# Graph layers and a top-2 mixture of experts on one core: batch groups of 2, 3, 2, 1 instead of 3, 2, 2, 1, an earlier scatter of group 0, the residual kept in memory, 16-bit weight copies

## What was changed

`GROUPS` becomes [2, 3, 2, 1], and `LEAD` goes from 4 to 6, so the first combined quad stays in oct 12 (group 0 now has 6 octs, group 1 has 8, in octs 6 to 13). The scatters of group 0 (now 32) begin in the mask loop of batch 6 and go on in that of batch 7, ten in each; before, ten of batch 0 were issued in that of batch 7. The residual row `x1b` of each batch is stored to memory (`x1_d`) and loaded again for its quad, where ScalarE recomputed it from `xhat2` and the kept mean and deviation. ScalarE now normalises all four tiles of a quad (two before, VectorE the other two), and VectorE's last part of a quad moves to the next oct. The weight copies move the same bytes as 16-bit integers. The experts' numbers are read for two octs at a time.

```diff
-    GROUPS = [3, 2, 2, 1]
+    GROUPS = [2, 3, 2, 1]
-    LEAD = 4
+    LEAD = 6
     C0 = O0[1] + LEAD
+    x1_d = nc.dram_tensor("residual", (P, NT, H), f32).ap()
...
+            def keep_x1(b):
+                sp.wait_ge(dve_h, pair_no(1, b + 1, PAIRS - 1) + 1)
+                sp.dma_start(x1_d[:, b * T:(b + 1) * T, :], x1b[:]).then_inc(x1_kept, 16)
+            def x1_load(c):
+                wait(sp, dve_out, c - 1)
+                if c < 2:
+                    sp.wait_ge(x1_kept, 16 * NB)
+                sp.dma_start(uc[c % 2], x1_d[:, c * QT:(c + 1) * QT, :]).then_inc(x1_in[c % 2], 16)
...
+            early = [(b, n) for b in range(GROUPS[0]) for n in range(KSEL * T)]
+            def scatter_next(count):
+                for b, n in early[:count]:
+                    scatter(b, range(n, n + 1))
+                del early[:count]
             for b in range(NB):
-                if b == NB - 1:
-                    scatter(0, range(6))
+                if b >= NB - 2:
+                    scatter_next(6)
                 if b > 0:
                     layernorm1(b)
                 for p in range(PAIRS):
                     mask_odd(b, p, b % 2)
                     if b == 0 and p == 0:
                         layernorm1(0)
-                    if b == NB - 1:
-                        scatter(0, range(6 + p, 7 + p))
-            scatter(0, range(6 + PAIRS, KSEL * T))
-            for b in range(1, NB):
+                    if b >= NB - 2:
+                        scatter_next(1)
+            scatter_next(len(early))
+            for b in range(GROUPS[0], NB):
                 scatter(b, range(KSEL * T))
...
             def combine(c):            # ScalarE
-                wait(act, dve_out, c)
 -                for t in range(QT):
-                    nc.scalar.activation(uc[:, t, :], xhat2[...], ACT.Identity, scale=std2[...],
-                                         bias=mean2[...]).then_inc(act_x1c, 1)
                 rsqrt(mvc[:, :, 1], dve_varc, c + 1, lnc[:], rc0[:], act_lnc, act_rsc)
...
-                for t in range(ACT_NORMS):     # ACT_NORMS = 2
+                for t in range(QT):
...
-                V.tensor_copy(wc[:, r % OCT, :], pack[:, bass.ds(e, 1), 0:WCOLS].rearrange("p o c -> p (o c)"))\
-                    .then_inc(dve_wc, 1)
+                V.tensor_copy(wc16[:, r % OCT, :],
+                              pack16[:, bass.ds(e, 1), 0:2 * WCOLS].rearrange("p o c -> p (o c)")).then_inc(dve_wc, 1)
```

More of the change, by code:

```diff
@@ L68, in gnn_moe_kernel @@
         xhat2 = sb("xhat2", [P, NT, H])
-        mean2 = sb("mean2", [P, NT])
-        std2 = sb("std2", [P, NT])
         gates = sb("gates", [P, NT, KSEL])
@@ L167, in gnn_moe_kernel @@
         yc = xh1[:, 0:QT, :]
-        uc = xh1[:, QT:2 * QT, :]
+        uc = [xh1[:, QT:2 * QT, :], xb[:, 0:QT, :]]
         oc = h1[:, :, :].rearrange("p (u t) d -> p u t d", u=2)
@@ L205, in gnn_moe_kernel @@
         xh2_kept = sem("xh2_kept")
+        x1_kept = sem("x1_kept")
+        x1_in = [sem(f"x1_in{u}") for u in range(2)]
         pe_gate, dve_m1, pe_rank, dve_rank = sem("pe_gate"), sem("dve_m1"), sem("pe_rank"), sem("dve_rank")
@@ L218, in gnn_moe_kernel @@
         dve_varc, act_lnc, act_rsc = sem("dve_varc"), sem("act_lnc"), sem("act_rsc")
-        dve_rstdc, act_x1c, act_nc = sem("dve_rstdc"), sem("act_x1c"), sem("act_nc")
+        dve_rstdc, act_nc = sem("dve_rstdc"), sem("act_nc")
         act_gated = sem("act_gated")
@@ L257, in gnn_moe_kernel @@
         LAG = 2
-        ACT_NORMS = 2
         AHEAD = 3
@@ L296, in step_loads @@
                 copy_x(b)
+                if b > 2:
+                    keep_x1(b - 3)
                 for p in range(2):
@@ L324, in _ @@
                 step_loads(b, pieces[(b - 1) * per:b * per])
+            keep_x1(NB - 3)
             keep(NB - 3)
@@ L328, in _ @@
             sp.wait_ge(pool_mask, NB * PAIRS)
+            keep_x1(NB - 2)
             sp.dma_start(pack[:, :, 0:F], w1_d.rearrange("e h f -> h e f")).then_inc(pack_in, 16)
@@ L365, in oct_io @@
                     out_store(o - C0, u)
+                    x1_load(o - C0 + 2)
                 y_store(2 * o + 1, g, 1)
@@ L375, in _ @@
             keep(NB - 1)
+            keep_x1(NB - 1)
             for g in range(NG):
@@ L378, in _ @@
                 for o in range(start, end):
+                    if o == C0 - 2:
+                        x1_load(0)
+                        x1_load(1)
                     oct_io(o, g, o % 2 if o >= C0 else None)
@@ L385, in _ @@
                 out_store(c, c % 2)
+                if c + 2 < CQ:
+                    x1_load(c + 2)
             for u in range(2):
@@ L654, in experts_before @@
             def experts_before(s):
+                n = 2 * OCT if s < O0[NG] * OCT else LAG
                 return nc.values_load_multi_w_load_instructions(
-                    emap[0:1, bass.ds(s, OCT)], engines=(mybir.EngineType.PE,), min_val=0, max_val=E - 1,
+                    emap[0:1, bass.ds(s, n)], engines=(mybir.EngineType.PE,), min_val=0, max_val=E - 1,
                     skip_runtime_bounds_check_because="place_tiles() clamps them to 0..E-1")[1]
@@ L669, in down, with oct @@
                 m.then_inc(pe_y, 1)
-            def oct(o, first=False, last=False, early=False, tight=False):
-                ex = experts_before(o * OCT)
+            def oct(o, last=False, early=False, tight=False):
+                if o % 2 == 0:
+                    before[:] = experts_before(o * OCT)
+                ex = before[o % 2 * OCT:]
                 for r in range(OCT):
@@ L685, in oct @@
                     m.then_inc(pe_up, 1)
-                    if not (first and r < LAG):
+                    if s >= LAG:
                         down(s - LAG, (r - LAG) % OCT, ex[r])
@@ L700, in _ @@
             pe.wait_ge(dve_tiles, 1)
+            before = []
             for o in range(EARLY):
-                oct(o, first=o == 0, early=True)
+                oct(o, early=True)
             pe.wait_ge(dve_tiles, NG)
@@ L1041, in elu2 @@
                 wait(dve, act_xh2, (i - 1) * T)
+                wait(dve, x1_kept, (i - 1) * 16)
                 me.wait(n)
@@ L1049, in stats2 @@
                 ln_stats(1, lambda t: x1b[:, t, :], (2 * p, 2 * p + 1))
[L1051 to L1055, removed]
             def make_mask(b, p, parity):
@@ L1196, in step @@
                         low(1, i - 1, p - 1)
-                    if p == 2 and at > 1:
-                        keep_stats(i - 2)
                     if placing is not None and p < GROUPS[placing]:
@@ L1258, in _ @@
             ln_rstd(NB + 3, kinds(NB))
-            keep_stats(NB - 1)
             def routing(s):
@@ L1291, in routing @@
                     place_tiles(NG - 1)
+            wc16, pack16 = wc[:].bitcast(mybir.dt.int16), pack[:].bitcast(mybir.dt.int16)
             def copy_weights(s, r, e):
                 wait(dve, act_h, s - (OCT - 1))
-                V.tensor_copy(wc[:, r % OCT, :], pack[:, bass.ds(e, 1), 0:WCOLS].rearrange("p o c -> p (o c)"))\
-                    .then_inc(dve_wc, 1)
+                V.tensor_copy(wc16[:, r % OCT, :],
+                              pack16[:, bass.ds(e, 1), 0:2 * WCOLS].rearrange("p o c -> p (o c)")).then_inc(dve_wc, 1)
             def result(s, r, e):
@@ L1305, in result, with experts_of @@
                                 ALU.add).then_inc(dve_y, 1)
-            def experts_of(s, n=EPAD + AHEAD + OCT):
+            def experts_of(s, n=EPAD + AHEAD + 2 * OCT):
                 return nc.values_load_multi_w_load_instructions(
@@ L1335, in combine @@
                 if part == 4:
-                    dve.wait_ge(act_x1c, (c + 1) * QT)
-                    link(V.tensor_tensor(uc, uc, beta[:].unsqueeze(1).broadcast_to([P, QT, H]), ALU.add))
+                    dve.wait_ge(x1_in[u], (c // 2 + 1) * 16)
+                    link(V.tensor_tensor(uc[u], uc[u], beta[:].unsqueeze(1).broadcast_to([P, QT, H]), ALU.add))
                 if part == 5:
@@ L1342, in combine @@
                         .then_inc(dve_rstdc, 1)
[L1343 to L1347, removed]
                 if part == 7:
@@ L1353, in combine, with oct @@
                     wait(dve, o_out[u], (c - u) * 8)
-                    V.tensor_tensor(oc[:, u, :, :], yc, uc, ALU.add).then_inc(dve_out, 1)
-            def oct(o, first=False, quad=None, early=False):
-                ex = experts_of(o * OCT)
+                    V.tensor_tensor(oc[:, u, :, :], yc, uc[u], ALU.add).then_inc(dve_out, 1)
+            def oct(o, quad=None, early=False):
+                if o % 2 == 0:
+                    of_two[:] = experts_of(o * OCT)
+                ex = of_two[o % 2 * OCT:]
                 for r in range(OCT):
@@ L1370, in oct @@
                     if quad is not None:
-                        combine(*quad, r)
+                        c, u = quad
+                        if r == 0 and c > 0:
+                            combine(c - 1, 1 - u, 7)
```

(8 more changed lines are left out.)

## What the kernel has to compute

```python
def gnn(x, w_rel1, w_root1, b1, w_rel2, w_root2, b2, adj):
    masks = [(adj == 1) & (adj != 1), adj == 1]      # the first is empty
    deg = max(mask.sum(axis=2), 1)
    conv = x @ w_root + b + sum_r (mask_r^T x / deg_r) @ w_rel[r]
    h = elu(conv(x, layer 1)); h = elu(conv(h, layer 2))
    return h

def ffn(x, gate_w, gate_b, w1, b1, w2, b2, gamma, beta):   # 16 experts, 2 chosen, hidden 256
    logits = x @ gate_w + gate_b
    topk_w = softmax(top 2 of logits)
    h = relu(x @ w1[e] + b1[e]); expert_out = h @ w2[e] + b2[e]
    y = x + sum of topk_w * expert_out of the two chosen experts
    return layernorm(y) * gamma + beta

x = x + gnn(layernorm(x), ..., adj)
x = x + ffn(layernorm(x), ...)
```

## The kernel as it stood

| what | value |
|---|---|
| time, median of 3 runs | 595.51 us (594.45 to 597.09) |
| time of the profiled execution | 593.95 us |
| its span | 592.2 us |
| TensorE busy | 467.4 us (79%) |
| VectorE busy | 443.2 us (75%) |
| ScalarE busy | 342.9 us (58%) |
| GpSimd busy | 385.1 us (65%) |
| the 128 gathers (L447) | 131.2 us busy, 46.2 us idle before them, 45.9 of it "issue" |
| the 128 scatters (L437) | 125.9 us busy, 41.1 us idle before them, 37.7 of it "issue" |
| mean DMA rate | 189 GB/s |

### Profiler output for the unedited kernel

One profiled execution on the slowest core, in us unless ns is written; L12 is line 12 of the kernel. 1 busy time (PEld: TensorE's weight loads), 2 busy tenths in 40 slices (PEclk: granted clock), 3 DMA queues, 4 the chain that ended last, 5 costly groups with the idle time before them and its releaser, 6 DMA issues.

```text
span 592.2 us, 13199 instructions
## 1 busy us (share of the span) xinstructions
PE 467.4 (79%) x3793; PEld 447.0 (75%) x3793; DVE 443.2 (75%) x1816; ACT 342.9 (58%) x986; POOL 385.1 (65%) x364
## 2 busy tenths in 40 slices
PE   0487898999999977987949779999998998988000
PEld 0476898989998877977848779999988887878000
DVE  2554796989898989888766665554598988989664
ACT  1122436464554524344435356777899999999643
POOL 1865565555454466677777777777777777377770
PEclk9988999999999989999868699999999999999655
DMA  8597877787868681416935346666666667575321
GB/s 197 180 285 253 302 221 261 242 275 237 281 214 303 213 289 69 154 52 226 304 107 153 110 122 183 185 182 181 186 163 187 180 177 189 139 189 138 102 67 44
DMA packets 124117, 111.66 MB, mean 189 GB/s; under 512 B 8048, under 2 KB 110736, under 8 KB 123920
## 3 DMA queue, kind: packets, MB, share of 16 engines
q1 hardware_dynamic: 114112, 93.34, 50.8%
q0 software_dynamic: 8192, 16.79, 10.3%
q10 hardware_dynamic: 1744, 0.69, 0.8%
HBM read 65.18 MB, written 37.75 MB: 174 GB/s over the span
## 4 chain that ended last, share of the span: by engine, by line
PE 30%; DVE 27%; ACT 17%; issue 12%; POOL 6%; DMA 6%; DVEq 0%; SPq 0%; POOLq 0%; ACTq 0%
PE AG L665 9%; PE AG L504 7%; ACT hid L893 6%; PE AG L682 5%; POOL gath L447 4%; ACT gath L866 4%; DVE vv L1024 4%; DMA adj_st<-in_adj 3%; DVE st L967 3%; DMA xhat<-in_x 2%; PE TR L651 2%; DVE sm L1015 2%; PE GP L682 2%; DVE topi L1083 2%; ACT xn L743 2%
## 5 line engine op out<-in xcount | busy, mean ns | idle before, releaser
L447 POOL DMA_INDIRECT gath<-expert_outputs,pos x128 | 131.2, 1025 | 46.2 <-issue 45.9
L437 POOL DMA_INDIRECT expert_inputs<-xhat,pos x128 | 125.9, 983 | 41.1 <-issue 37.7
L665 PE MATMUL AG<-pack,hid 128*128 x768 | 125.2, 287 | 13.1 <-DVE ysb L1303 6.2
L665 PEld LDWEIGHTS AG<-pack,hid 128*128 128x128 f32 x768 | 104.0, 197 | 21.8 <-issue 21.2
L504 PE MATMUL AG<-zp,mask_even 128*128 128x258 f32 (+1 forms) x512 | 79.7, 300 | 10.4 <-DVE vv L1024 8.9
L504 PE MATMUL AG<-zp,mask_odd 128*128 128x258 f32 (+1 forms) x512 | 79.7, 299 | 8.4 <-DVE vv L1024 5.1
L1303 DVE TENSOR_TENSOR ysb<-AG,pack 128x128 f32<-128x128 f32 x192 | 54.5, 284 | 37.6 <-PE AG L665 37.2
L781 ACT ACTIVATE ee<-vv,neg 128x256 f32<-128x256 f32 x64 | 32.6, 509 | 84.0 <-DVE vv L1024 83.2
L893 ACT ACTIVATE hid<-AG,wc 128x128 f32<-128x128 f32 x216 | 66.3, 370 | 23.2 <-PE AG L682 22.9
L414 POOL TENSOR_SCALAR mask_even<-adj_st 128x1024 fp32r<-128x1024 int32 x16 | 48.1, 3007 | 45.1 <-DMA adj_st<-in_adj 33.5
L504 PEld LDWEIGHTS AG<-zp,mask_even 128*128 128x128 f32 x512 | 67.8, 197 | 12.6 <-issue 11.2
(11 more groups left out here) (145 smaller groups left out, 964.9 us busy)
## 6 DMA issues: line engine op xcount, KB each, us to landing
adj_st<-in_adj SPq DMA_DIRECT2D x32, 1024.0 KB, 6.1
expert_inputs<-zero SPq DMA_DIRECT2D x48, 256.0 KB, 8.0
xs<-expert_inputs SPq DMA_DIRECT2D x48, 256.0 KB
expert_outputs<-ysb SPq DMA_DIRECT2D x48, 256.0 KB
xhat<-in_x SPq DMA_DIRECT2D x8, 512.0 KB, 7.5
xhat<-xn SPq DMA_DIRECT2D x8, 512.0 KB, 3.4
out<-h SPq DMA_DIRECT2D x16, 256.0 KB, 2.3
xb<-xhat SPq DMA_DIRECT2D x7, 512.0 KB, 3.5
```

The source lines that it names most:

```text
L437: pool.indirect_dma_start(xs_d[g][:, :], bass.IndirectOffsetOnAxis(ap=pos[:, b, k, t:t + 1], axis=0), xhat2[:, b * T + t, :], None).then_i ...
L447: pool.indirect_dma_start(gath[c % 4][:, t * KSEL + k, :], None, y_d[g][:, :], bass.IndirectOffsetOnAxis(ap=pos[:, n // T, k, n % T:n % T ...
L665: m = nc.tensor.matmul(YB[r % 2][:, 0:H], hid[:, r % 4, half, :], pack[:, bass.ds(e, 1), W2C + half * H:W2C + (half + 1) * H] .rearrange(" ...
```

## Expected

GpSimd's queue was taken to bound the kernel after the graph steps; with smaller terms, the 96 gathers start near 451 and end near 587, 8 us later, with an unchanged tail: 603 us, 597 to 609.

## On the chip

Change in run time: +2.3%.

| | before | after |
|---|---|---|
| time, median | 594.98 us (590.3 to 597.09, 4 runs) | 605.76 us (604.88 to 608.42, 4 runs) |
| ratio, 95% interval | | 1.0229 [1.0179, 1.0279] |
| profiled execution, its span | 593.95 us, 592.2 us | 606.63 us, 604.9 us |

The account below looks back on a forecast made before the run.

Parts of the forecast that it names:

- The step that no gather waits for anything but 0.30 us of issue: GpSimd's queue after the graph steps: 118 scatters, then 128 gathers, none waiting for more than 0.30 us of issue, busy until 578.3.
- The step that the next 96 gathers need all stores of group 1, so that GpSimd waits about 20 us and starts them 8 us later: GpSimd, through with 32 gathers near 430, waits about 20 us for oct 13's last store; 96 gathers start about 8 us later.
- The step that the first gather could start near 388: GpSimd after the graph steps: ten scatters move into batch 6's masks, so the first gather could start near 388.
- The step that ScalarE loses four activations and gains two norms, which gives 1.6 us back in two octs: ScalarE in octs 12 and 13: four residual activations fewer, two norms more per quad, about 0.8 us per oct, 1.6 us back.
- The step that scatters among the masks and the stores of the residual may hold the graph steps up by 1 or 2 us: Graph steps: scatters among the masks of batch 6, with the residual's stores, may hold them up by 1 or 2 us.
- The step that the copies in 16 bits are off this path: Weight copies as 16-bit integers: off the path of GpSimd's queue that sets the time; no size given.
- The step that the tail is as long as before: After the gathers end near 587, the tail is as long as before; some 14 us of combine followed them before the change.

## Looking back

### Why the time was as forecast, and the reason was not

The prediction gave 603 us (597 to 609), and 605.76 us were measured, ratio 1.0229 [1.0179, 1.0279]. The side and the size came out; the main reason given for them did not hold. That the time lies in the range is luck. The sum put 8 us on a wait of GpSimd for oct 13. In the kernel before GpSimd had 7.2 us to spare further on, so only about 1 us of the 8 could have reached the end; most of the loss came from the octs, which the prediction had made shorter.

In what follows an oct is eight slot tiles of the expert work, 24 in all; from oct 12 on each also combines one quad of four tiles. GpSimd gathers the experts' outputs in one queue of 128 gathers; the 33rd is the first of group 1 in the changed kernel, the 81st the first of group 2 in both.

**What set the time.** The main cause is that each oct that also combines a quad takes 10.99 us instead of 10.21, and that the octs ahead of them are longer too. With the old groups of 3, 2, 2, 1 put back and all else of the change kept, the kernel took 602.74 us, ratio 1.0173 [1.0132, 1.0213]: three quarters of the loss. With groups, norms, last part and reads as before, and only the residual in memory and the 16-bit copies kept, it took 594.67 us, ratio 1.0002 [0.9965, 1.0039], with octs of 10.23 us. Two edits make the octs longer. ScalarE got two more norms per quad, between its Ln (the start of the LayerNorm's 1/deviation) and the next quad's gates, where it has no slack: 4.33 us became 5.13, and with two norms back on VectorE the oct fell to 10.57 us. And the experts' numbers are read for two octs at once: octs 6 to 11, which combine no quad, took 48.21 us before and 50.30 after; with two norms on VectorE they took 50.47, and 48.67 when the reads were of one oct besides. The longer octs reach the end because the last 48 gathers wait for the last store of oct 19, issued at 510.10 us before and at 518.08 after. What VectorE's moved last part costs stays unclear: with it put back too the oct took 10.48 us, and the times overlap.

The profiled executions, one of each kernel, show how far each part goes, without what varies in the graph steps ahead (us, by the starts of rows):

| kernel | octs 6 to 11 | octs 12 to 19 | last store of oct 5 to gather 81 |
|---|---|---|---|
| before | 48.21 | 82.33 | 134.76 |
| before, with the new groups | 48.24 | 82.14 | 136.57 |
| only the residual in memory and the 16-bit copies | 48.20 | 81.75 | 136.50 |
| changed, norms and reads as before | 48.67 | 86.21 | 139.32 |
| changed, with the old groups | 50.45 | 87.95 | 143.81 |
| changed | 50.30 | 87.98 | 144.76 |

Of the 10.0 us that gather 81 moved, the old groups give back 1.0, and norms and reads 5.4. Two paths end there close together, the store of oct 19 at 518.08 and GpSimd's queue, which alone would have brought gather 81 to 521.8 instead of 524.56. So no single part gives back the whole.

**The step that no gather waits for anything but 0.30 us of issue** failed. The prediction shows for it only rows around the first gather; in the kernel before, gather 81 waited 7.54 us for the stores of oct 19. The grouped row of the page had it: 45.9 us of "issue" in 127 gathers is 0.36 us each, and 45.9 less 127 times 0.30 is 7.8 us, nearly all of it this one wait. Not GpSimd's queue alone but the store of oct 19 and then the queue bounded the kernel.

**The step that the next 96 gathers need all stores of group 1, so that GpSimd waits about 20 us and starts them 8 us later.** The wait came, 12.84 us, and gather 33 started at 457.35 instead of 442.64, later than the 451 forecast: the last store of oct 13 was issued at 453.23 instead of 448.50, and the gather started 4.12 us behind it, where 2.3 us were taken. But this wait is not what cost the time. With those gathers reading the experts' inputs in place of their outputs, so that nothing waits for oct 13, gather 33 started at 443.53, the wait came back as 12.94 us ahead of gather 81, and the kernel took 604.59 us, ratio 1.0231. What the new groups cost where the octs are not longer is open. The kernel before with nothing but the new groups took 591.68, 595.48, 601.94 and 602.06 us, and the kernel before took 590.73 to 594.77 beside it; in the profiled one, of 591.68, gather 81 came 1.8 us later (the table above). Why these four spread so is not shown. With norms and reads as before, but the new groups and the moved last part kept, the kernel took 602.20 us, ratio 1.0126 [1.0069, 1.0182], and with these two put back as well 594.67. Part of that difference lies ahead of all gathers: its profiled execution issued the last store of oct 5 at 384.24 us, where the kernel before did at 379.56.

**The step that the first gather could start near 388.** It started at 404.35. Ten scatters fewer were left after the graph steps, but GpSimd came to batch 2 at 270 us, and that batch's places, in a group of three batches that is placed in the last graph step, were ready at 282.6: a wait of 12.56 us. The wait for oct 13 covered this miss.

**The step that ScalarE loses four activations and gains two norms, which gives 1.6 us back in two octs.** Wrong in sign. ScalarE, busy 10.27 of 10.30 us in an oct of the kernel before, was read as one budget. It is two stretches: from the gates to the Ln the oct waits for VectorE's sum and statistics of the gated rows, and 5.87 us stayed 5.87 us when 1.73 us of activations were taken out of it, ScalarE waiting 16.4 us in 12 octs; from the Ln to the gates the two norms were added at full price. Octs 12 and 13 took 23.13 us together, where they took 20.73. The reads of two octs at once, which the prediction gave no term, cost 2.09 us in octs 6 to 11.

**The step that scatters among the masks and the stores of the residual may hold the graph steps up by 1 or 2 us.** The first expert matmul started at 309.51 us, before the change at 307.33. That is of the size forecast, but no more than the spread: in the six kernels with the changed graph steps it started between 306.1 and 313.2. The stores of the residual alone did not hold it up: with them, but the old groups and scatters, it started at 305.0 and 305.7 us in two kernels.

**The step that the copies in 16 bits are off this path.** They cost nothing that the time shows (594.67 us with them and the residual in memory), and they are no shorter. The page's rows, before and after:

```profile
L1296 DVE COPY wc<-pack 128x258 f32 x195 | 60.2, 310 | 20.6 <-issue 11.2
```

```profile
L1320 DVE COPY wc<-pack 128x516 int16 x195 | 59.7, 308 | 19.1 <-ACT hid L923 13.6
```

310 ns for 258 elements of 32 bits, 308 ns for 516 of 16 bits. The Trainium skill, "VectorE: DVE Perf Modes", section "The perf-mode tier table", has a copy within SBUF at four elements per cycle in bf16 and at two in fp32, the same bytes per cycle. The trace agrees, for 16-bit integers: 308 ns against 310.

**The step that the tail is as long as before.** Nearly: 14.62 us after the last gather, 13.93 before. Between gather 81 and the tail another 1.8 us were lost. Gathers 113 and 114, the first two of group 3, waited 1.43 and 1.86 us there; the last store of all (563.78 us) stands in SyncE's queue behind the output store of quad 11 (562.81 us), which VectorE's moved part releases. That this order made the wait is read from the rows and not shown by a run.

### What to carry to other kernels

An engine that is busy all through a period can still have stretches of different owners in it: find the instruction at which it takes another engine's result, measure the time on each side of it, and take work out only of the side that it owns (here 1.73 us out of one side gave nothing, and two norms, 0.76 us of work, put into the other made it 0.8 us longer). Before a wait is priced, follow the same queue to its end and look for the next wait behind it, since a queue that will wait again absorbs what it loses now. A group's mean idle time that is a little above the usual one (0.36 against 0.30 us) may be one long wait, and a wait for a store to land may stand under "issue". And where two paths end close together, as the store of oct 19 and GpSimd's queue here, putting back one edit alone gives back less than that edit costs.

### What was not expected of the hardware

Reading the experts' numbers into registers for two octs at once was dearer and not cheaper than twice for one (TensorE reads 16 at once instead of 8, VectorE 21 instead of 13). Octs 6 to 11, which have no quad, took 50.2 to 50.5 us in the six kernels that read for two octs, the changed one among them, and 48.2 to 48.7 us in the four that read for one, the kernel before among them. In these octs of the kernel before TensorE had no gap of 0.25 us or more; in the changed one it stood idle for 0.61, 0.42 and 0.60 us at the start of octs 6, 8 and 10. VectorE's idle time ahead of the first weight copy was 0.97 to 1.13 us in each of the six octs before, and 1.64, 1.56 and 1.48 in every second one after, which is less in sum; so the longer octs do not come from that sum. That one long gap is covered worse than two short ones fits these rows, but no run tries TensorE's reads and VectorE's apart.

The time from the issue of the last store of a group to the first gather behind it was 4.22 us before and 6.48 after, and 4.12 ahead of gather 33 after. In the other kernels the time from the store of oct 19 to gather 81 was 4.2 to 6.7 us. Nothing in the rows says why.
